# Copying the high parts of half of the hidden layer on VectorE instead of GpSimd

## What was changed

POOL's function `hi` goes: POOL is left with the gathers and the scatters. VectorE gets a function `h1h`, which makes the same copies with the same waits, and calls it in each slot directly ahead of `h1l(u, 0)`, the function that makes the low parts out of them: two copies of 128x512 in a full slot, one of 4 x 128 elements in a half one. ScalarE keeps its half of the copies.

```diff
--- before.py
+++ after.py
@@ -987,17 +987,6 @@
 
         @block.gpsimd
         def _(pool):
-            def hi(u):
-                par = u % 2
-                pool.wait_ge(s_g2, u - 1)
-                if half(u):
-                    pool.wait_ge(s_silu, PAIRS1 * u + 2)
-                    pool.tensor_copy(h1_hi[:, par, 0:4, 0:P], h1[:, 0:4, 0:P]).then_inc(s_hhi[0], 1)
-                else:
-                    for j in range(2):
-                        pool.wait_ge(s_silu, PAIRS1 * u + j + 1)
-                        pool.tensor_copy(h1_hi[:, par, 2 * j:2 * j + 2, :], h1[:, 2 * j:2 * j + 2, :]).then_inc(s_hhi[0], 1)
-
             def gather(u):
                 if u >= FIRST + 2:
                     pool.wait_ge(s_xt, u - FIRST - 1)
@@ -1020,7 +1009,6 @@
             for u in range(FIRST, LAST):
                 if u + 2 < LAST:
                     gather(u + 2)
-                hi(u)
                 if u - 2 >= FIRST:
                     send(u - 2)
             send(LAST - 2)
@@ -1277,6 +1265,17 @@
                     dve.tensor_reduce(h1[:, 2 * j:2 * j + 2, 0:P], bank[j].rearrange("p (a v t) -> p a t v", a=2, v=2),
                                       X, ALU.add).then_inc(s_sum, 1)
 
+            def h1h(u):
+
+                dve.wait_ge(s_g2, u - 1)
+                if half(u):
+                    dve.wait_ge(s_silu, PAIRS1 * u + 2)
+                    dve.tensor_copy(h1_hi[:, u % 2, 0:4, 0:P], h1[:, 0:4, 0:P]).then_inc(s_hhi[0], 1)
+                else:
+                    for j in range(2):
+                        dve.wait_ge(s_silu, PAIRS1 * u + j + 1)
+                        dve.tensor_copy(h1_hi[:, u % 2, 2 * j:2 * j + 2, :], h1[:, 2 * j:2 * j + 2, :]).then_inc(s_hhi[0], 1)
+
             def h1l(u, q):
                 dve.wait_ge(s_hhi[q], rounded(u))
                 at = (u % 2, slice(4 * q, 4 * q + 4), slice(0, tokens(u)))
@@ -1306,6 +1305,7 @@
                 w2l(version(u))
                 if half(u):
                     sums(u, (2, 3))
+                h1h(u)
                 h1l(u, 0)
                 w1l(version(u) + 1)
                 xl(u + 1)
```

## The program it belongs to

```python
logits = relu(xf @ Wr1 + br1) @ Wr2 + br2
gates = softmax(logits, axis=-1)
tg, ti = top_k(gates, 2)
tg = softmax(tg / 2, axis=-1)
out = silu(xf @ Ws1 + bs1) @ Ws2 + bs2
for e in range(8):
    h = silu(xf @ We1[e] + be1[e]) @ We2[e] + be2[e]
    w = sum(tg * (ti == e), axis=-1)
    out = out + w[:, None] * h
```

## Where the time went without the edit

| | |
|---|---|
| time, median of 3 (lowest to highest) | 463.98 us (463.54 to 464.83) |
| the profiled execution's own time; its span | 465.02 us; 463.2 us |
| PE busy | 432.9 us, 93% |
| DVE busy | 355.0 us, 77% |
| ACT busy | 314.0 us, 68% |
| POOL busy | 236.3 us, 51% |
| POOL copies into h_hi of full slots (L999) | 30, 31.6 us, mean 1079 ns |
| slots | about 190 to 415 us of the span |
| in 205 to 405 us: PE, DVE, ACT, POOL busy | 196.7, 165.2, 158.3, 142.1 us |

### One profiled run, no edit

The page is one execution under the profiler, slowest core; times in us unless marked ns, Lnnn a source line. Parts: engine busy times, 40 slices in busy tenths (PEclk is TensorE's granted clock), DMA queues, the critical chain, the costliest instruction groups (busy, mean ns, idle before and its releaser), DMA issues.

```text
span 463.2 us, 9043 instructions
## 1 busy us (share of the span) xinstructions
PE 432.9 (93%) x3414; PEld 392.3 (85%) x3414; DVE 355.0 (77%) x485; ACT 314.0 (68%) x577; POOL 236.3 (51%) x162
## 2 busy tenths in 40 slices
PE   2889999989999799999999999999999999999995
PEld 1766656446889699999999999999999999999995
DVE  4853976593489788789868788887888898785997
ACT  6862414473954569678868967787886778787465
POOL 3020699780000327486858948686784866261000
PEclk9999999999999899999999999999999999999998
DMA  8354341111000687478766847876684877213805
GB/s 287 107 162 149 103 187 47 39 51 47 0 1 3 239 289 275 154 279 282 264 233 226 290 176 283 278 258 241 226 296 169 289 272 262 104 46 101 276 2 181
DMA packets 28225, 83.08 MB, mean 179 GB/s; under 512 B 3525, under 2 KB 18446, under 8 KB 21398
## 3 DMA queue, kind: packets, MB, share of 16 engines
q1 hardware_dynamic: 24006, 71.49, 44.3%
q0 software_dynamic: 3744, 10.23, 5.8%
q10 hardware_dynamic: 432, 0.79, 0.5%
HBM read 72.78 MB, written 9.31 MB: 177 GB/s over the span
## 4 chain that ended last, share of the span: by engine, by line
PE 49%; DVE 14%; issue 5%; DMA 3%; POOL 1%; ACT 1%; SPq 0%; DVEq 0%; POOLq 0%; ACTq 0%
PE psum L1182 22%; PE psum L1167 18%; PE psum L1160 4%; PE psum L1162 2%; DVE hrow L1470 2%; DVE h_lo L1283 2%; PE psum L1196 2%; DMA xs<-rows_d,sources 2%; DVE stats L1454 1%; DMA raw<-ys_d 1%; DVE odd L1402 1%; DMA ys_d<-y,places 1%; POOL h_hi L999 1%; DVE w L1254 0%; ACT h_hi L1070 0%
## 5 line engine op out<-in xcount | busy, mean ns | idle before, releaser
L1283 DVE TENSOR_TENSOR h_lo<-scratch,h_hi 128x1024 fp32r<-128x1024 f32 (+1 forms) x64 | 68.1, 1069 | 26.0 <-POOL h_hi L999 19.9
L1005 POOL DMA_INDIRECT xs<-rows_d,sources x39 | 61.1, 1566 | 51.6 <-DVE sources L1434 33.5
L1182 PE MATMUL psum<-w,h_hi 128*128 128x256 f32 x464 | 83.4, 283 | 3.3 <-DVE h_lo L1283 3.3
L1012 POOL DMA_INDIRECT ys_d<-y,places x39 | 71.0, 1821 | 15.5 <-issue 8.2
L1182 PEld LDWEIGHTS psum<-w,h_hi 128*128 128x128 f32 x464 | 71.4, 191 | 3.7 <-issue 3.7
L1167 PE MATMUL psum<-x_split,w 128*128 128x256 f32 x576 | 71.4, 283 | 2.9 <-issue 1.6
L1167 PEld LDWEIGHTS psum<-x_split,w 128*128 128x128 f32 x576 | 69.2, 188 | 4.2 <-issue 2.4
L1182 PE MATMUL psum<-w,h_lo 128*128 128x256 f32 x232 | 64.9, 280 | 0.0
L1182 PE MATMUL psum<-w_hi,h_hi 128*128 128x256 f32 x208 | 59.7, 287 | 0.0
L1182 PE MATMUL psum<-w_hi,h_lo 128*128 128x256 f32 x208 | 58.8, 283 | 0.0
L1182 PE MATMUL psum<-w_lo,h_hi 128*128 128x256 f32 x208 | 58.8, 283 | 0.0
(11 more groups left out here) (216 smaller groups left out, 938.0 us busy)
## 6 DMA issues: line engine op xcount, KB each, us to landing
raw<-in_W_dram SPq DMA_DIRECT2D x28, 1024.0 KB, 5.2
odd<-in_W_dram SPq DMA_DIRECT2D x24, 1024.0 KB, 5.3
image<-in_x_dram SPq DMA_DIRECT2D x6, 768.0 KB, 7.3
rows_d<-hrow SPq DMA_DIRECT2D x4, 512.0 KB, 2.9
raw<-ys_d SPq DMA_DIRECT2D x8, 256.0 KB, 5.0
odd<-ys_d SPq DMA_DIRECT2D x8, 256.0 KB, 6.6
image<-in_x_dram SPq DMA_DIRECT2D x4, 384.0 KB, 6.5
b_rows<-in_b_dram SPq DMA_DIRECT2D x1, 1152.0 KB
```

The lines of the kernel that those rows point to most:

```text
L1005: pool.indirect_dma_start(xs[:, u % 2, j, :], None, rows_d, bass.IndirectOffsetOnAxis(ap=sources[:, tile:tile + 1].bitcast(U32), axis=0)). ...
L1012: pool.indirect_dma_start(ys_d, bass.IndirectOffsetOnAxis(ap=places[:, tile:tile + 1].bitcast(U32), axis=0), y[:, u % 2, j, :], None).then ...
L1182: mm = pe.matmul(RB[:, 0:M] if last and j else G2[par][:, j * M:(j + 1) * M], h[:, par, ic, j * P:(j + 1) * P], w[wpar][:, ic, :], start=( ...
L1283: dve.tensor_tensor(h1_lo[:, at[0], at[1], at[2]], h1[:, at[1], at[2]], h1_hi[:, at[0], at[1], at[2]].bitcast(F32), ALU.subtract).then_inc ...
```

## On the chip

About level: a run takes 0.36% less time than it did.

The changed kernel takes 462.44 us (median of 7 runs, 461.68 to 463.08) against 463.98 us, 1.5 us less, or 0.33% by the medians. The ratio of the two, with its 95% interval, is 0.9964 (0.9948 to 0.9981).

What follows compares the result with a forecast made beforehand. TensorE was taken to set the time in the slots, losing only waits for VectorE's weight low parts. Terms of -2.1 us (waits), +1.2 us (half slots) and +0.3 us (last slot) gave -0.6 us: 463.4 us, between 461.9 and 465.9 us.

Steps and rivals of the forecast that it cites:

- TensorE is the bound, and its waits ahead of first products are where to win: In the slots TensorE hardly stops; it loses tenths of a microsecond before some first products, awaiting VectorE's weight low parts.
- the two largest groups: TensorE's waits ahead of first products for weight low parts: 2.9 us together, nearly all that the change can win there.
- The copy goes at about twice the rate of a subtraction: VectorE, full slots: two copies cost 0.6 us, not 1.18 us; h_lo and next low parts come 0.4 us earlier; thought likelier.
- that case: Copy at the subtraction's rate: half slots cost 6 x 0.5 + 3 x 0.2 us, the last 0.6 us; 466.1 us.
- The full slots win 2.1 us: Full slots: with the faster copy, about 2.1 us of TensorE's waits for weight low parts go.
- The half slots cost 1.2 us and the last one 0.3 us: Copy ahead of x_split: about 0.2 us in six of nine half slots, 1.2 us; 0.3 us more behind the last slot.
- the two terms: The full slots' gain of 2.1 us in waits and the half slots' cost of 1.2 us plus 0.3 us, summed separately.
- The rival, POOL's freedom: Rival of the follow-up experiments: the gain comes from POOL reaching its gathers and scatters earlier; no chance given.
- The outcome called most likely: Whole kernel: time within 0.3% of before, chance 0.52; faster by over 0.3% had 0.27, slower 0.21.
- The sum, -0.6 us: Whole kernel: -2.1 us of waits, +1.2 us in half slots, +0.3 us behind the last slot.

## Looking back

### Why the prediction was right in its range and its direction, and too small in its sum

**The main cause.** VectorE no longer stands idle until POOL's copies are there (19.9 us in 15 full slots before, none after). It makes them itself in 0.79 us, the step to the next instruction included, starts the silu's low part 0.36 us earlier, and with it everything behind: the low parts of the next slot's weight and tokens, and TensorE's first products, which wait for both. With the copy moved in the full slots alone the kernel took 460.54 us against 463.89 us beside it, 3.4 us less. In half slots VectorE never waited for POOL, and the copy only delays x_split, by 0.45 us: with the copy moved in the half slots alone the kernel took 464.61 us, and with it in both 462.44 us, 1.9 us more than with the full slots alone. 3.4 won and 1.9 lost make the measured 1.5 us. By the length of the slots in the traces it is 2.9 us won and 1.5 us lost, 1.4 us in all.

**TensorE is the bound, and its waits ahead of first products are where to win: right.** Of the ten such waits before, eight stood elsewhere than behind a half slot's VectorE work (3.5 of 3.9 us), and all eight are gone; all nine waits of the changed kernel stand behind a half slot's, 0.23 to 0.74 us each. One row was misread: the wait of 0.23 us ahead of a half slot's first products (at 369.93 us) was counted into the two largest groups, of 2.9 us, but it belongs to a third one, of 0.5 us, which the forecast left out.

**The copy goes at about twice the rate of a subtraction: right.** The forecast put two copies at 0.6 us, at the rate of a subtraction 1.18 us. The pair lasts 0.75 to 0.76 us in 14 of 15 slots and a single copy 0.42 us by itself, against 0.68 us of a subtraction of this size; the start-to-start step within the pair is 0.34 us. That is in line with the Trainium skill, "VectorE: DVE Perf Modes", section on mode 2x_2P, by which an operation that reads a single tensor within SBUF uses both read ports. That this term decides the sign was said ahead and was shown: with a copy that reads two operands (684 ns instead of 421 ns) the kernel took 466.46 us, 0.6% more than before. That 466.1 us had been forecast for that case is in part luck: the forecast took 2.1 us as won, though by its own words nothing came earlier at that rate, and 4.2 us as lost. In the trace the waits that don't stand behind half slots shrank by 2.5 us, and those behind half slots grew by 5.7 us.

**The full slots win 2.1 us: the step that failed.** They won 3.4 us. The sum was made of the waits alone: 2.9 us in the two largest groups, between 198 and 402 us, were called nearly all that could be won. That the low parts would come 0.4 us earlier was right (0.36 us), and so was the size of the visible waits that go: with the copy moved in full slots alone they shrank by 2.2 us, from 3.9 to 1.7 us, over the whole of the slots, 167.96 to 410.63 us. But the slots became 2.9 us shorter (242.67 to 239.78 us), because the groups of products did too. The same 48 products held the chain for 0.43 + 5.90 us with a wait and for 5.46 us without, so 0.87 us came back where 0.43 us were counted. The forecast put this term at nothing. The last 0.5 us of the 3.4 us lie outside the slots or within the spread of the two medians.

**The half slots cost 1.2 us and the last one 0.3 us: a little small.** In the presence of the full slots' copies they cost 1.9 us (1.5 us by the length of the slots). The forecast gave six of nine half slots a cost of 0.2 us, from a copy of 0.3 us and a slack of 0.1 us; three were to hide it. In the trace a single copy with the step to the subtraction takes 0.45 us, since that waits for the copy's result, and all nine have a wait.

**The forecast didn't see that the two terms are coupled, but the runs show it.** When the first products behind a half slot start 0.46 us later, the next group's start is later too, and the weight that it needs is in time. In the kernel with the copy moved in the half slots alone, the waits elsewhere shrank from 3.5 us to less than 1 us though VectorE stood idle as before. Half slots alone therefore cost only 0.7 us, as the same late start was paid one unit later before, and 1.9 us when the full slots' waits were gone.

**The rival, POOL's freedom.** POOL's busy time fell by 48 us, and it would be natural to credit that. It isn't so: with POOL just as free and the slower copy the kernel lost time, and with POOL held in each slot until VectorE had made its high parts, so that it scattered as late as before (4.0 us later than in the change), the slots lasted 241.21 us against 241.24 us in the change (463.0 us in all, ratio to before 0.9976, interval 0.995 to 1.0001). POOL wasn't limiting: neither kernel's TensorE waits for gathered rows within the slots.

**Size.** 463.4 us was predicted, 462.44 us came, within the range of 461.9 to 465.9 us. The outcome called most likely, no change by over 0.3%, was missed by a hair: it is 0.33% by the medians and 0.36% by the ratio, whose interval (0.19 to 0.52%) holds 0.3% too. The sum, -0.6 us, is less than half of the measured 1.5 us.

What stays open: why a group of products is longer behind a wait; and behind the slots the changed kernel's profile loses 0.54 us (TensorE's last products end 48.28 us after the last half slot's successor began, 47.74 us before). The same 48.28 us stand in the trace of the kernel with full slots alone, and 47.74 us in that with POOL held back, so neither the half slots' copies nor VectorE's work there explain it.

### What to carry to other kernels

A copy may move to a busier engine, if that engine otherwise stands waiting for the copy's result; where it doesn't wait, leave the copy where it is: here the full slots alone (460.54 us) beat the whole change (462.44 us). Price a wait of TensorE with the group behind it, since an identical group may be up to 0.46 us longer when it starts from a wait (5.90 against 5.44 us). And when work is moved away from POOL, look at what the two engines then do at the same time, not at how free POOL became.

### What the runs showed of the hardware

A copy of 128x512 within SBUF on VectorE is held up when it meets one of POOL's: with POOL copying a constant into a spare tile at the same moment, VectorE's took 834 ns instead of 421 ns, in all 30 cases where POOL copied beside it, and 415 ns in the 9 where it didn't. POOL's second copy in each full slot took 0.62 us there, as by itself. The Trainium skill, "SBUF — State Buffer", section "SBUF: two separate sides", says that the two engines share one pair of ports under an exclusive lock, which POOL's operations contend for with VectorE's in a two-port mode or with two inputs in SBUF (the latter only against a POOL operation that reads SBUF), and that the one which starts first keeps it for its whole instruction. For copy against copy the trace agrees: POOL's copies, which had begun first, ended at 369.04 and 369.80 us, and VectorE's each 0.28 us later, at 369.32 and 370.08 us.

VectorE's subtractions, which read two tensors, feel it less. Those of 128x2048 take 2.28 to 2.32 us beside POOL's copies, while POOL's own went from 0.61 us alone to 2.6 us beside them. In the kernel before, 11 of POOL's 30 copies in full slots ran beside a subtraction and took 1.68 to 1.94 us, the other 19 took 0.60 to 0.63 us. In the kernel whose POOL copied a constant into a spare tile behind h_lo of each slot, 15 subtractions of 128x1024 ran beside a copy of POOL's. Five took the usual 1.22 to 1.23 us; there POOL's copy began within 0.02 us of the subtraction. The other ten took 1.30 to 1.66 us. In nine of them POOL was still at its instruction before, a gather or a copy, when the subtraction began, and started its copy 0.28 to 0.59 us later; the later it started, the longer the subtraction took (0.28 us: 1.30 us; 0.39 us: 1.46 us; 0.59 us: 1.66 us). One of them, and POOL's two copies beside it:

```profile
347.98 1.66 DVE L1298 TENSOR_TENSOR h_lo<-scratch,h_hi 128x1024 fp32r<-128x1024 f32 x1
```

```profile
348.55 2.23 POOL L997 CAST spare<-small 128x512 fp32r<-128x512 f32 x2
```

What decides who waits here was not tried.
